# A fourth residual batch's up products before the experts, its down products in the experts' last step

## The edit

`res_up` of batch 0 begins before the last values product, and the residual products are dealt out between the last turns, logits and ranks in another order. The up products of batch 3 are made before the experts' first tile; ScalarE's gelus of that batch stand ahead of the experts' first steps. In step NT the experts' program now makes the up products of batch 4 and the down products of batch 3, and the residual stage begins with batch 5. ScalarE copies the last attention values before it sets the bias of two banks, and its wait for the scatters stands in the experts' step 1.

```diff
@@ attention, tensor @@
+                pe.wait_ge(prob_ready, J * NB)
+                res_up(pe, 0, 0, 0)
+                values(NB - 1, 1, (0, 1))
                 rank(NB - 3, 1)
-                values(NB - 1, 1, (1, 2, 3))
+                values(NB - 1, 1, (2, 3))
                 turn_xn(NB - 2, 0)
+                res_up(pe, 0, 0, 1)
                 out_proj(NB - 1, 1)
                 logits(NB - 2, 0)
-                pe.wait_ge(prob_ready, J * NB)
+                res_up(pe, 0, 0, 2)
+                res_up(pe, 0, 0, 3)
                 for c in range(IC):
-                    res_up(pe, 0, 0, c)
+                    res_up(pe, 1, 1, c)
                 rank(NB - 2, 0)
-                res_up(pe, 1, 1, 0)
-                res_up(pe, 1, 1, 1)
                 turn_xn(NB - 1, 1)
-                res_up(pe, 1, 1, 2)
-                logits(NB - 1, 1)
-                res_up(pe, 1, 1, 3)
                 pe.wait_ge(res_loaded, 16)
                 pe.wait_ge(prep_w, 3)
                 pe.wait_ge(probT_ready, J * NB)
                 res_down(pe, 0, 0, 0, 0)
+                logits(NB - 1, 1)
+                res_down(pe, 0, 0, 0, 1)
+                res_down(pe, 0, 0, 0, 2)
                 rank(NB - 1, 1)
-                for j in range(1, J):
-                    res_down(pe, 0, 0, 0, j)
+                res_down(pe, 0, 0, 0, 3)
                 for c in range(IC):
                     res_up(pe, 2, 0, c)
                     res_down(pe, 1, 1, 1, c)
                 res_down(pe, 2, 0, 2, 0)
+                res_up(pe, 3, 1, 0)
+                res_down(pe, 2, 0, 2, 1)
+                res_up(pe, 3, 1, 1)
@@ attention, scalar @@
+                o_copy(NB - 1, 1)
+                xnT_copy(NB - 2, 0)
                 bias_in(act, 0, 0)
                 bias_in(act, 1, 1)
-                o_copy(NB - 1, 1)
-                xnT_copy(NB - 2, 0)
...
+                res_high(act, EARLY, EARLY % 2)
                 res_keep(act, 0)
@@ attention, vector @@
                 coefs_after(NB - 1, 1)
+                res_low(ve, EARLY, EARLY % 2)
@@ experts, tensor @@
                     wait(pe, h_ready, IC * (t - 1) + c + 1)
+                    if t == 0:
+                        pe.wait_ge(h2_ready, IC * EARLY + c + 1)
...
                 turn(0, 0)
-                for j in range(1, J):
-                    res_down(pe, 2, 0, 2, j)
+                res_down(pe, 2, 0, 2, 2)
+                res_up(pe, 3, 1, 2)
+                res_down(pe, 2, 0, 2, 3)
+                res_up(pe, 3, 1, 3)
...
                         if isinstance(t, int) and t == NT:
                             pe.wait_ge(h_ready, IC * (NT - 1) + c + 1)
-                            res_up(pe, EARLY, EARLY % 2, c)
+                            res_up(pe, EARLY + 1, (EARLY + 1) % 2, c)
                         if real(t - 1):
                             down(t - 1, e if k % 2 else e - 1, (k - 1) % 4, c)
+                        if isinstance(t, int) and t == NT:
+                            res_down(pe, EARLY, EARLY % 2, EARLY % 4, c)
                         if c == 1 and real(t - 2):
                             back(t - 2)
@@ experts, scalar @@
-                act.wait_ge(moe_zeroed, 64)
-                act.wait_ge(s_ready, NB)
-                for k in range(2):
-                    act.wait_ge(scattered[k], 16 * J * NB // 2)
+                res_gelu(act, EARLY, EARLY % 2, 0)
                 in_high(0, 0)
                 out_high(0, 0)
+                res_gelu(act, EARLY, EARLY % 2, 1)
                 s_norm(0, 0)
+                res_gelu(act, EARLY, EARLY % 2, 2)
+                res_gelu(act, EARLY, EARLY % 2, 3)
...
                     if isinstance(t, int) and t == NT - 1:
-                        res_high(act, EARLY, EARLY % 2)
+                        res_high(act, EARLY + 1, (EARLY + 1) % 2)
...
                         gelu(t, e, k, 2)
+                        if t == 1:
+                            act.wait_ge(moe_zeroed, 64)
+                            act.wait_ge(s_ready, NB)
+                            for n in range(2):
+                                act.wait_ge(scattered[n], 16 * J * NB // 2)
@@ residual, tensor @@
-                for b in range(EARLY + 1, NB + 1):
+                for b in range(EARLY + 2, NB + 1):
                     step(b, b % 2, b % 4)
@@ residual, scalar @@
-                res_high(act, EARLY + 2, EARLY % 2)
-                for b in range(EARLY + 1, NB + 1):
+                weigh(EARLY, EARLY % 2)
+                bias_in(act, EARLY + 1, (EARLY + 1) % 4)
+                res_high(act, EARLY + 3, (EARLY + 3) % 2)
+                for b in range(EARLY + 2, NB + 1):
                     step(b, b % 2, b % 4)
@@ residual, vector @@
-                res_low(ve, EARLY + 2, EARLY % 2)
```

More of the change, by code:

```diff
@@ L540, in tensor @@
                     step(i, i % 2)
-                values(NB - 1, 1, (0,))
+                pe.wait_ge(prob_ready, J * NB)
+                res_up(pe, 0, 0, 0)
+                values(NB - 1, 1, (0, 1))
                 rank(NB - 3, 1)
-                values(NB - 1, 1, (1, 2, 3))
+                values(NB - 1, 1, (2, 3))
                 turn_xn(NB - 2, 0)
+                res_up(pe, 0, 0, 1)
                 out_proj(NB - 1, 1)
                 logits(NB - 2, 0)
-                pe.wait_ge(prob_ready, J * NB)
+                res_up(pe, 0, 0, 2)
+                res_up(pe, 0, 0, 3)
                 for c in range(IC):
-                    res_up(pe, 0, 0, c)
+                    res_up(pe, 1, 1, c)
                 rank(NB - 2, 0)
-                res_up(pe, 1, 1, 0)
-                res_up(pe, 1, 1, 1)
                 turn_xn(NB - 1, 1)
-                res_up(pe, 1, 1, 2)
-                logits(NB - 1, 1)
-                res_up(pe, 1, 1, 3)
                 pe.wait_ge(res_loaded, 16)
@@ L1146, in step @@
                         for c in range(2):
-                            res_gelu(act, EARLY, EARLY % 2, c)
+                            res_gelu(act, EARLY + 1, (EARLY + 1) % 2, c)
                     if real(t - 2):
@@ L1155, in step @@
                     if isinstance(t, int) and t == NT:
-                        res_high(act, EARLY + 1, (EARLY + 1) % 2)
+                        res_high(act, EARLY + 2, (EARLY + 2) % 2)
                         for c in range(2, IC):
-                            res_gelu(act, EARLY, EARLY % 2, c)
+                            res_gelu(act, EARLY + 1, (EARLY + 1) % 2, c)
                     if real(t - 1):
@@ L1219, in step @@
                     if isinstance(t, int) and NT - 1 <= t <= NT:
-                        res_low(ve, EARLY + t - (NT - 1), (EARLY + t - (NT - 1)) % 2)
+                        res_low(ve, EARLY + 1 + t - (NT - 1), (EARLY + 1 + t - (NT - 1)) % 2)
                     if real(t):
@@ L1290, in step @@
                     for c in range(IC):
-                        if late(b, EARLY + 1):
+                        if late(b, EARLY + 2):
                             res_up(pe, b, u, c)
```

## The program it belongs to

```python
# x: (16, 512, 128); 16 batches of 512 tokens, D = 128
x = layernorm(x + attention(x))                      # one head, softmax over 512 keys
a = layer_norm(x) * g + b                            # gate norm, S = 8192 tokens
combine, dispatch = top1_gate(a, wg, capacity=1024)  # 8 experts, position by cumsum
disp = einsum('sec,sm->ecm', dispatch, a)
h = gelu(einsum('ecm,emi->eci', disp, inter_w) + inter_b)      # 128 -> 512
eo = einsum('eci,eim->ecm', h, output_w) + output_b            # 512 -> 128
moe = einsum('sec,ecm->sm', combine, eo)
rh = gelu(a @ res_inter_w + res_inter_b)             # residual MLP "up", 128 -> 512
r = rh @ res_output_w + res_output_b                 # residual MLP "down", 512 -> 128
coef = softmax(a @ res_coef)
out = layernorm(x + r * coef[:, :1] + moe * coef[:, 1:] + x)   # the last x: residual of the block
```

## Baseline

| what | value |
| --- | --- |
| median of 3 runs | 409.43 us |
| time of the profiled execution | 408.98 us |
| its span | 407.1 us |
| TensorE (PE) busy | 392.0 us, 96% |
| VectorE (DVE) busy | 327.0 us, 80% |
| ScalarE (ACT) busy | 310.7 us, 76% |
| GpSimd (POOL) busy | 282.8 us, 69% |
| TensorE's idle time between 178 and 214 us | 3.0 us |
| start of the first expert up product (TensorE) | 211.44 us |
| GpSimd's first and last factor start | 333.02 and 394.01 us |
| GpSimd's last `norm` ends | 398.35 us |
| VectorE's last writes wait for a store | 0.26 us, to 400.79 us |

### Its profile

One profiled execution on the slowest core, in us unless ns is written; L12 is line 12 of the kernel. 1 busy time (PEld: TensorE's weight loads), 2 busy tenths in 40 slices (PEclk: granted clock), 3 DMA queues, 4 the chain that ended last, 5 costly groups with the idle time before them and its releaser, 6 DMA issues. The chain is left out here.

```text
span 407.1 us, 8061 instructions
## 1 busy us (share of the span) xinstructions
PE 392.0 (96%) x2278; PEld 314.2 (77%) x2278; DVE 327.0 (80%) x1156; ACT 310.7 (76%) x640; POOL 282.8 (69%) x292
## 2 busy tenths in 40 slices
PE   8999999999999999988999999999999999999991
PEld 7667777777677777756888888888877899999991
DVE  5558888878888888886439999999996468998994
ACT  4888687888887778878858888888877776877761
POOL 3255687888888878775730666666657739999993
PEclk9999999999999999999999999999999999999996
DMA  8671255441121110400034123233111033333312
GB/s 245 254 265 52 80 183 176 177 172 65 42 66 57 35 35 33 136 5 9 11 104 138 60 89 97 89 119 104 49 39 48 15 129 105 104 105 131 129 53 78
DMA packets 27086, 39.48 MB, mean 97 GB/s; under 512 B 4718, under 2 KB 10861, under 8 KB 27042
## 3 DMA queue, kind: packets, MB, share of 16 engines
q1 hardware_dynamic: 22512, 34.58, 25.3%
q0 software_dynamic: 4096, 4.08, 3.4%
q10 hardware_dynamic: 434, 0.31, 0.3%
HBM read 22.16 MB, written 21.23 MB: 107 GB/s over the span
## 5 line engine op out<-in xcount | busy, mean ns | idle before, releaser
L1168 POOL DMA_INDIRECT moe_dram<-e_out,s_in x64 | 68.1, 1063 | 50.5 <-ACT e_out L1107 34.4
L255 POOL DMA_INDIRECT slots_dram<-rows,slot_all x64 | 63.4, 990 | 27.3 <-issue 15.5
L183 PEld LDWEIGHTS bank<-res_out,h 128*128 128x128 f32 x448 | 57.6, 191 | 4.4
L172 ACT ACTIVATE h<-bank,vecs 128x512 f32<-128x512 f32 x64 | 43.3, 684 | 21.2 <-PE bank L167 21.2
L428 PE MATMUL bank<-probT,x_in 128*128 128x512 f32 x128 | 57.9, 594 | 0.9 <-issue 0.8
L183 PE MATMUL bank<-res_out,h 128*128 128x128 f32 x448 | 58.2, 275 | 0.0
L592 ACT ACTIVATE prob<-bank,nmax 128x512 f32<-128x512 f32 x64 | 43.2, 687 | 16.3 <-DVE nmax L708 16.3
L1096 ACT ACTIVATE h<-bank,vecs 128x512 f32<-128x512 f32 x64 | 43.9, 690 | 10.5 <-PE bank L1044 6.8
L1366 POOL TENSOR_SCALAR res<-y,mean,rs 128x128 f32<-128x128 f32 x56 | 48.6, 878 | 2.4 <-issue 2.0
L1209 DVE TENSOR_TENSOR hL<-h,hH 128x512 fp32r<-128x512 f32 x64 | 45.9, 718 | 2.2
L618 ACT ACTIVATE probT<-bank 128x512 f32<-128x512 f32 x64 | 35.8, 595 | 10.9 <-PE bank L468 10.5
(11 more groups left out here) (185 smaller groups left out, 1021.9 us busy)
## 6 DMA issues: line engine op xcount, KB each, us to landing
slots_dram<-empty_t SPq DMA_DIRECT2D x4, 1056.0 KB, 7.6
s_in<-slots_dram SPq DMA_DIRECT2D x16, 264.0 KB, 2.6
xt_in<-x_T SPq DMA_DIRECT2D x16, 256.0 KB
x_in<-x_tok SPq DMA_DIRECT2D x16, 256.0 KB, 2.6
moe_dram<-zero_t SPq DMA_DIRECT2D x4, 1024.0 KB
moe<-moe_dram SPq DMA_DIRECT2D x16, 256.0 KB, 2.8
out<-res SPq DMA_DIRECT2D x14, 256.0 KB, 2.0
wi_in<-inter_w SPq DMA_DIRECT2D x8, 256.0 KB, 3.1
```

The source lines that it names most:

```text
L172: act.activation(h2[:, u, c], psum[c][:], ACT.Gelu_apprx_tanh, bias=res_bias[:, c:c + 1])\
L183: mm = pe.matmul(R, h2[:, u, c, j * P:(j + 1) * P], res_out[:, c], start=False, stop=(c == IC - 1), skip_group_check=True)
L255: po.indirect_dma_start(out=slots_dram, out_offset=bass.IndirectOffsetOnAxis(ap=slot_all[:, b, j:j + 1], axis=0), in_=rows[:, b, j], in_of ...
L1168: po.indirect_dma_start(out=moe_dram, out_offset=bass.IndirectOffsetOnAxis(ap=s_in[:, t % RING, j, D:D + 1].bitcast(U32), axis=0), in_=e_o ...
```

## Timing with the edit

The kernel needs nearly the same time, 0.45% more.

The changed kernel took 411.46 us (median of 20 runs, 410.79 to 414.67); the kernel before took 409.72 us in 20 runs beside it. The ratio is 1.0045, with a 95% interval of 1.0032 to 1.0058: slower by 0.45%, about 1.8 us (1.7 us between the two medians).

What follows compares the result with a forecast made beforehand. The prediction took GpSimd's full normalisation queue, begun after the last expert scatters, to set the end. Down products add 1.8 us, earlier experts take off 0.2 us: 409.4 + 1.6 = 411.0 us, range 409.4 to 412.5.

Steps and rivals of the forecast that it cites:

- GpSimd and not TensorE sets the end: Residual stage: GpSimd's normalisation, 48.6 + 14.8 us with only 2.4 us idle between, ended last; TensorE, busy almost everywhere, does not.
- The down products cost their own time at that place: Experts' last step: two blocks at about 0.89 us each, 1.8 us, come ahead of the turn back of the last tile but one.
- The sum: Whole kernel: 409.4 us plus 1.6 us from the later last scatter gives 411.0 us.
- the last tile's scatters would follow without a pause: Experts' end: four scatters from 315.13 us and the last tile's four run without a pause, POOL being the slower there.
- the experts begin 0.2 us sooner: Experts' start: if every TensorE wait ahead is filled, they begin about 0.2 us sooner than 211.44 us.
- 3.0 us of TensorE's waits ahead of the experts: Ahead of the experts: the change removes 3.0 us of waiting and moves 2.8 us of one batch's up products there.
- The waits that it named: TensorE ahead of the experts: 0.65 us before a rank and 0.60 us before the first turn of an expert tile.
- strongest way to a slowdown: First expert tile: its load lands no earlier, the 0.60 us wait stays, longer filler delays experts 0.6 us; about 412.0 us.
- 1.8 - 0.2 = 1.6 us: Experts' end: last scatter 1.6 us later, from 1.8 us of down products less 0.2 us of earlier experts.
- its lead in the residual stage: Residual stage: TensorE gets some 3 us ahead, which buys nothing.

## Review

### Why the prediction was right

**The main cause.** The changed kernel is slower, 411.46 us against 409.72 us, because two blocks of batch 3's down products now run on TensorE ahead of the turn back of the last expert tile but one (the transpose that GpSimd's scatters of that tile wait for). GpSimd's wait for that output grew from 0.95 to 2.76 us. The other two blocks, ahead of the last turn back, cost nothing more, for that tile's scatters stood in the queue behind the late ones. GpSimd's scatters of those tiles, the loads of the expert output and GpSimd's normalisation, whose full queue of 65 us sets the end, all begin later. With nothing but those down products put behind the last turn back, the kernel took 409.26 us, 0.1% under the kernel before, and the first factor of the normalisation came at 333.06 us after 335.66 us, where the kernel before had it at 333.02 us.

**That GpSimd and not TensorE sets the end: shown.** The prediction read it from the chain of waits and from the 2.4 us of idle time in 65 us of GpSimd's last phase. Leaving out about 10 us of TensorE's residual products moved the time by 0.4 us only, to 411.02 us, which is not clear of noise (by TensorE's busy time 6.9 us less, for its clock fell after its waits). Leaving out three of GpSimd's 56 normalisations moved it by 1.6 us, to 409.82 us. The phase itself lasted 65.3 us before, 65.2 us after, 65.3 us with the down products put back and 65.3 us with less TensorE work: it moves as a block. That does not make it fixed: with the three normalisations left out the others became 14 ns slower each on average, and no run changed what VectorE does beside them.

**The down products cost their own time at that place: right.** The sum had 1.8 us for two blocks. GpSimd's wait ahead of the scatters of the last tile but one was 0.95 us before, 2.76 us in the changed kernel and 0.95 us again with the down products put back: 1.81 us. That the last tile's scatters would follow without a pause was right too.

**That the experts begin 0.2 us sooner: wrong in sign.** The prediction let all 3.0 us of TensorE's waits ahead of the experts be filled by 2.8 us of up products. The waits that it named went, but 0.20, 0.60 and 0.71 us of others came, for a gelu, for the normalised rows of the last batch and for the low half of batch 2, so that only half was won. They belong to the new order and not to the added products: with the new order alone the same three stood there. With the down products put back, and with attention starting at the same time as in the profile before, the experts began 0.9 us later (212.36 after 211.44 us). The prediction's strongest way to a slowdown had such a delay, 0.6 us of it, through a wait for the first tile's load that stays; in the changed kernel that wait was gone, and the delay came all the same. With the new order and no extra products the time was 409.63 us.

**Why the error hardly showed: in part luck.** In that same pair of profiles (down products put back, and the kernel before) the first of the last eight scatters starts 0.93 us later, but the last one ends only 0.11 us later (326.35 after 326.24 us), and the factor starts 0.04 us later. The eight take 10.29 us there and 11.11 us before; in the changed kernel they take 10.64 us. A scatter takes longer when it starts during certain VectorE operations (last section). Before, that happened to three of the eight, in the changed kernel to two, and with the down products put back to one. The changed kernel has one such VectorE subtraction fewer in this stretch; that another was missed is a matter of timing. The prediction had nothing of this. So the sum as it came out in the profiles is 1.8 us for the down products, 0.9 us for the later experts and 0.5 us back from the scatters, 2.2 us, where the forecast had 1.8 - 0.2 = 1.6 us. It fits the profiles: GpSimd's last normalisation ended 2.5 us later (400.88 after 398.35 us), and 0.33 us of that came from the start of attention (8.23 after 7.90 us), ahead of the change. The medians differ by 1.7 us; the rest lies within the spread from one execution to the next. The forecast came this near because two errors, 1.1 us and 0.5 us, went opposite ways.

**What TensorE won, bought nothing.** The forecast said so of its lead in the residual stage. The lead is spent on a wait of 1.6 us for batch 4's bias, and on waits for VectorE's low halves of the residual inputs, 2.3 us over the whole kernel.

### What to carry to other kernels

When the last stage is a full queue on another engine, TensorE's order matters only for what starts that queue: put filler behind the last product that the queue waits for, and not between. A busy share of 96% doesn't name the bottleneck; follow the chain that ended last, and check the idle time inside the suspected queue. Ask what a wait is for before counting it as won: here 3.0 us of waits were filled with 2.8 us of work in a new order, and 1.5 us of other waits came. When work is taken away from an engine to test it, look at its clock as well as its waits.

### What the runs showed of the hardware that was not expected

A scatter on GpSimd took 0.97 us in most rows and up to 1.43 us in some. The long ones among the last eight start while VectorE is inside its subtraction with two SBUF inputs (`res_low`, 0.69 us). The changed kernel's timeline, VectorE and GpSimd:

```profile
317.89 0.69 DVE L158 TENSOR_TENSOR xL<-kept_T,xH 128x512 fp32r<-128x512 f32 x1 [5.21 <-ACT xH L153]
...
318.11 1.32 POOL L1185 DMA_INDIRECT moe_dram<-e_out,s_in  x1 [2.76 <-ACT e_out L1119]
...
324.66 0.69 DVE L158 TENSOR_TENSOR xL<-kept_T,xH 128x512 fp32r<-128x512 f32 x1 [2.94 <-ACT xH L153]
...
324.88 1.32 POOL L1185 DMA_INDIRECT moe_dram<-e_out,s_in  x1 [0.30 <-issue]
```

And with the down products put back:

```profile
321.55 0.97 POOL L1185 DMA_INDIRECT moe_dram<-e_out,s_in  x1 [0.30 <-issue]
...
321.74 0.69 DVE L158 TENSOR_TENSOR xL<-kept_T,xH 128x512 fp32r<-128x512 f32 x1 [2.07 <-ACT xH L153]
```

At 317.89 us VectorE was first by 0.22 us and had 0.47 us to go; the scatter took 0.35 us more than 0.97. At 321.55 us the scatter was first and took 0.97 us. The same holds in the kernel before: its scatters at 315.13, 319.35 and 324.81 us took 1.32, 1.32 and 1.43 us, and its subtractions start at 314.91, 319.13 and 324.70 us.

It is not the subtraction alone. In the experts' stage of the changed kernel most tiles have one scatter of 1.23 us, which starts just behind the start of a VectorE copy with one input:

```profile
242.02 0.41 DVE L1224 CAST hH<-h 128x512 fp32r<-128x512 f32 x1
242.05 1.23 POOL L1185 DMA_INDIRECT moe_dram<-e_out,s_in  x1 [0.30 <-issue]
...
243.56 0.74 DVE L1226 TENSOR_TENSOR hL<-h,hH 128x512 fp32r<-128x512 f32 x1
243.58 0.97 POOL L1185 DMA_INDIRECT moe_dram<-e_out,s_in  x1 [0.30 <-issue]
```

In all of these long rows the extra time is what VectorE's operation had left, less about 0.12 us: 0.47 left and 0.35 more, 0.58 and 0.46, 0.38 and 0.26. The lower pair of rows is an exception that 28 scatters of the changed kernel share: they start within 0.03 us behind the start of a subtraction and take 0.97 us, and the subtraction shown takes 0.74 us instead of 0.69.

The Trainium skill, page "SBUF — State Buffer", section "SBUF: two separate sides", says that VectorE and GpSimd share a pair of ports under an exclusive lock, and that a VectorE operation with two SBUF inputs takes it against a GpSimd operation that reads SBUF; whichever starts first has the pair for its whole instruction and the other is blocked. The traces agree for the scatter that comes second. They do not agree for a VectorE operation that comes second: the subtraction at 321.74 us starts inside a scatter of 0.97 us and takes its usual 0.69 us. Which part of a scatter needs the ports is open; no run isolated any of this.

A scatter's row is not the scatter's end. The last row ends at 328.75 us in the changed kernel, and the load that waits for the scatters leaves at 329.96 us, 1.2 us later. The Trainium skill, page "Perfetto Trace Analysis", section "DMA Instruction — SWDGE (GPSIMD)", says that the profiled interval of such a DMA ends when its descriptors are made and not when the data has moved; the 1.2 us agree with that.
